# A four-layer graph network on one core: the low-rank layer centred from the scaled value and the row's sum, its scaled copies on VectorE, and the last layer in 320 and 192 columns

**Trace summary.** How to read it: one execution, slowest core, us unless ns; L and a number is a source line. 1 busy time by engine, 2 the same in 40 slices (tenths; PEclk the granted TensorE clock), 3 DMA queues, 4 the chain that set the end, 5 groups by cost and what they waited for, 6 DMA issues and landing times.

```text
span 89.1 us, 1195 instructions
## 1 busy us (share of the span) xinstructions
PE 84.8 (95%) x392; PEld 63.7 (71%) x392; DVE 63.2 (71%) x150; ACT 53.3 (60%) x106; POOL 8.0 (9%) x29
## 2 busy tenths in 40 slices
PE   5999999999999999999999999999999999999970
PEld 3684579774468888898888886688888875676830
DVE  0696999918799895979999999389996017054050
ACT  4589797789989599927798560399700006305200
POOL 6868000000000000000000000510000000000000
PEclk9999999999999999999999999999999999999999
DMA  1799999999999920000770089990000000000003
GB/s 36 264 331 273 382 405 385 390 387 384 342 267 385 356 97 4 0 0 0 203 275 0 28 293 369 368 354 0 0 0 0 7 0 0 0 0 0 0 0 118
DMA packets 8468, 14.94 MB, mean 168 GB/s; under 512 B 1036, under 2 KB 1548, under 8 KB 8463
## 3 DMA queue, kind: packets, MB, share of 16 engines
q1 hardware_dynamic: 8317, 14.74, 47.8%
q10 hardware_dynamic: 146, 0.13, 0.5%
HBM read 14.61 MB, written 0.26 MB: 167 GB/s over the span
## 4 chain that ended last, share of the span: by engine, by line
PE 93%; DVE 2%; issue 1%; ACT 0%; DVEq 0%
PE ps_t L713 17%; PE ps_o L689 5%; PE ps_g L727 4%; PE ps_b L768 4%; PE ps_a L739 4%; PE ps_s L919 2%; PE ps_o L862 2%; PE ps_o L861 2%; PE ps_s L689 2%; PE ps_a L849 2%; PE ps_o L863 2%; PE ps_a L850 2%; PE ps_a L862 2%; PE ps_a L863 2%; PE ps_o L854 2%; PE ps_a L854 2%
## 5 line engine op out<-in xcount | busy, mean ns | idle before, releaser
L496 DVE TENSOR_TENSOR w_lo<-w,w_hi 128x1024 fp32r<-128x1024 f32 x20 | 23.3, 1216 | 0.0
L320 ACT CAST w_hi<-w 128x1024 fp32r<-128x1024 f32 x20 | 19.9, 1061 | 0.6 <-DMA w<-in_conv 0.6
L713 PE MATMUL ps_t<-pair_oh,type_n 128*128 128x512 f32 x64 | 16.9, 407 | 0.0
L713 PEld LDWEIGHTS ps_t<-pair_oh,type_n 128*128 128x128 f32 x64 | 11.7, 188 | 3.0 <-issue 0.5
L478 DVE TENSOR_SCALAR pair_oh<-iota,keys 128x512 fp32r<-128x512 f32 x16 | 6.7, 478 | 0.0
L451 ACT ACTIVATE r<-r,neg_mean 128x256 f32<-128x256 f32 x1 | 0.5, 509 | 10.1 <-DVE neg_mean L654 10.1
L314 ACT ACTIVATE type_n<-type_oh,norm_hl 128x256 fp32r<-128x256 f32 x14 | 6.2, 500 | 0.4 <-DVE type_oh L483 0.4
L490 DVE TENSOR_SCALAR type_n<-iota,keys,norm_hl 128x256 fp32r<-128x256 f32 x18 | 6.2, 405 | 0.0
L303 POOL TENSOR_TENSOR r<-h_hl 128x256 f32<-128x256 f32 x2 | 1.4, 739 | 48.0 <-DVE h_hl L635 48.0
L689 PE MATMUL ps_o<-zeros 128*128 128x256 bf16 x20 | 4.4, 418 | 1.1 <-DVE zeros L507 1.1
L689 PEld LDWEIGHTS ps_o<-zeros 128*128 128x128 bf16 x20 | 2.9, 148 | 2.2 <-DVE zeros L507 1.1
(11 more groups left out here) (287 smaller groups left out, 180.1 us busy)
## 6 DMA issues: line engine op xcount, KB each, us to landing
w<-in_conv SPq DMA_DIRECT2D x10, 1024.0 KB, 11.5
wkq<-in_wkq SPq DMA_DIRECT2D x4, 256.0 KB, 3.9
wv<-in_wv SPq DMA_DIRECT2D x1, 1024.0 KB, 7.7
w<-in_w SPq DMA_DIRECT2D x1, 1024.0 KB, 7.9
bias<-in_biases SPq DMA_DIRECT2D x1, 256.0 KB, 8.5
out<-h SPq DMA_DIRECT2D x2, 128.0 KB, 1.7
rows<-in_rows SPq DMA_DIRECT2D x1, 132.0 KB
r<-in_x ACTq DMA_DIRECT2D x1, 128.0 KB, 2.4
```

Source lines behind the costliest of these rows:

```text
L320: act.copy(flat(w_hi[:, c, :]), flat(w[:, c, :])).then_inc(done, 1)
L496: dve.tensor_tensor(flat(w_lo[:, c, :]), flat(w[:, c, :]), flat(w_hi[:, c, :]).bitcast(F32), ALU.subtract).then_inc(done, 1)
L713: last = pe.matmul(ps_t[i][:], type_n[:, c % NORM_RING, j, i * P:(i + 1) * P], pair_oh[:, c, :], start=(c == 0 and j == 0), stop=(c == EC ...
```

**Old kernel.**

- time, median of 3 runs (lowest to highest): 91.4 us (90.7 to 91.75)
- the profiled execution: its own time: 90.93 us
- the profiled execution: span: 89.1 us
- granted TensorE clock, mean: 1.00
- TensorE matmul busy: 84.8 us (95%)
- VectorE busy: 63.2 us (71%)
- ScalarE busy: 53.3 us (60%)
- last matmul of layer 1 issued: 72.79 us
- the scaled copies of layer 2 on ScalarE (L459, L461): 0.31 and 0.36 us
- a table load of ScalarE (L330, L345, L382): 1.28 us each

**Computes.**

```python
# layer 2 (low rank, 64)
h = relu((x - mean(x)) / sqrt(var(x) + 1e-5))
support = ((h @ U) * s) @ Vt
x = x + relu(segment_sum(support[col] * w[:, None], row) + bias)
# layer 3 (graph convolution, 512 x 512)
h = relu((x - mean(x)) / sqrt(var(x) + 1e-5))
h = h @ W.T + b
x = x + relu(segment_sum(norm[:, None] * h[row], col))
```

**Modification.** Layer 2: the mean is no longer formed. VectorE writes `512 * x - sum` for the low half of the row, ScalarE writes `sum - 512 * x` for the high half, and the cut at zero moves into the copies behind the transposes (with a factor -1 for the high half). The squares are of the same scaled value, and the root takes an epsilon of `1e-5 * 512 * 512`, so the factor 512 cancels. The two scaled copies `low` and `low_t` move from ScalarE to VectorE. Layer 3 is centred as before; its output columns are handled as 320 and 192 from the bias matmul to the store.

```diff
+LAST = ((0, 320), (320, 512))
...
-            for i in range(2):
+            for i, (a, b) in enumerate(LAST):
                 sp.wait_ge(S["x4_ready"], i + 1)
-                sp.dma_start(out_d[:, i * HALF:(i + 1) * HALF], x4[:, i * HALF:(i + 1) * HALF]).then_inc(S["stored"], 16)
+                sp.dma_start(out_d[:, a:b], x4[:, a:b]).then_inc(S["stored"], 16)
...
-            spread_of(0, x2)
-            act.wait_ge(S["u_done"], 1)
-            act.wait_ge(S["rstd2"], 1)
-            act.activation(low[:], ps_s[:, 0:RANK], ACT.Copy, scale=rstd[:, 2:3]).then_inc(S["low_ready"], 1)
-            act.wait_ge(S["q_done"], 1)
-            act.activation(low_t[:], ps_x[0:RANK, 0:P], ACT.Copy, scale=smalls[0:RANK, S2:S2 + 1]).then_inc(S["low_t_ready"], 1)
+            act.wait_ge(S["x2_ready"], 1)
+            act.activation(cen[:, HALF:D], x2[:, HALF:D], ACT.Identity, bias=tot[:, 0, 0:1], scale=-float(D)).then_inc(S["cen2_high"], 1)
+            act.activation(squares[:], x2[:], ACT.Square, bias=tot[:, 0, 0:1], scale=-float(D), accum_out=ssq[:, 0:1]).then_inc(S["ssq2"], 1)
+            act.wait_ge(S["ssq2"], 1)
+            act.wait_ge(S["eps_ready"], 2)
+            act.activation(std[:, 2:3], ssq[:, 0:1], ACT.Sqrt, bias=eps_d[:], scale=1.0 / D).then_inc(S["std2"], 1)
...
-            act.activation(y_sb[:, 0:HALF], w3_banks[0][:, 0:HALF], ACT.Copy, scale=rstd[:, 3:4]).then_inc(S["y_low"], 1)
+            a, b = LAST[0]
+            act.activation(y_sb[:, a:b], w3_banks[0][:, 0:b - a], ACT.Copy, scale=rstd[:, 3:4]).then_inc(S["y_low"], 1)
...
+            dve.memset(eps_d[:], LN_EPS * D * D).then_inc(S["eps_ready"], 1)
...
-            center(0, x2)
+            dve.wait_ge(S["x2_ready"], 1)
+            dve.tensor_scalar(cen[:, 0:HALF], x2[:, 0:HALF], float(D), tot[:, 0, 0:1], ALU.mult, ALU.subtract).then_inc(S["cen2_low"], 1)
+            dve.wait_ge(S["cen2_turned"], 1)
+            dve.tensor_scalar(flat(cen_t[:, 0:2, :]), cen_banks[0][:, 0:HALF], 0.0, None, ALU.max).then_inc(S["cen2_t_ready"], 1)
+            dve.wait_ge(S["cen2_turned"], 2)
+            dve.tensor_scalar(flat(cen_t[:, 2:4, :]), cen_banks[1][:, 0:HALF], -1.0, 0.0, ALU.mult, ALU.max).then_inc(S["cen2_t_ready"], 1)
             dve.wait_ge(S["std2"], 1)
             dve.reciprocal(rstd[:, 2:3], std[:, 2:3]).then_inc(S["rstd2"], 1)
+            dve.wait_ge(S["u_done"], 1)
+            dve.wait_ge(S["rstd2"], 1)
+            dve.tensor_scalar(low[:], ps_s[:, 0:RANK], rstd[:, 2:3], None, ALU.mult).then_inc(S["low_ready"], 1)
+            dve.wait_ge(S["q_done"], 1)
+            dve.tensor_scalar(low_t[:], ps_x[0:RANK, 0:P], smalls[0:RANK, S2:S2 + 1], None, ALU.mult).then_inc(S["low_t_ready"], 1)
...
-            dve.tensor_scalar(y_sb[:, HALF:D], w3_banks[1][:, 0:HALF], rstd[:, 3:4], None, ALU.mult).then_inc(S["y_high"], 1)
-            for i in range(2):
-                h = slice(i * HALF, (i + 1) * HALF)
+            a, b = LAST[1]
+            dve.tensor_scalar(y_sb[:, a:b], w3_banks[1][:, 0:b - a], rstd[:, 3:4], None, ALU.mult).then_inc(S["y_high"], 1)
+            for i, (a, b) in enumerate(LAST):
                 dve.wait_ge(S["l3_done"], i + 1)
-                dve.scalar_tensor_tensor(x4[:, h], l3_banks[i][:, 0:HALF], 0.0, x3[:, h], ALU.max, ALU.add).then_inc(S["x4_ready"], 1)
+                dve.scalar_tensor_tensor(x4[:, a:b], l3_banks[i][:, 0:b - a], 0.0, x3[:, a:b], ALU.max, ALU.add).then_inc(S["x4_ready"], 1)
...
-            pe.matmul(l3_banks[0][:, 0:HALF], norm_adj[:], bias3[:, 0:HALF], start=True, stop=False)
+            pe.matmul(l3_banks[0][:, 0:LAST[0][1]], norm_adj[:], bias3[:, 0:LAST[0][1]], start=True, stop=False)
...
-            pe.matmul(l3_banks[1][:, 0:HALF], norm_adj[:], bias3[:, HALF:D], start=True, stop=False)
+            pe.matmul(l3_banks[1][:, 0:D - LAST[0][1]], norm_adj[:], bias3[:, LAST[0][1]:D], start=True, stop=False)
...
-                    last = pe.matmul(w3_banks[i][:, 0:HALF], cen_t[:, c, :], w3[:, c, h], start=(c == 0), stop=(c == DC - 1))
+                    last = pe.matmul(w3_banks[i][:, 0:b - a], cen_t[:, c, :], w3[:, c, a:b], start=(c == 0), stop=(c == DC - 1))
...
-                pe.matmul(l3_banks[i][:, 0:HALF], norm_adj[:], y_sb[:, h], start=False, stop=True).then_inc(S["l3_done"], 1)
+                pe.matmul(l3_banks[i][:, 0:b - a], norm_adj[:], y_sb[:, a:b], start=False, stop=True).then_inc(S["l3_done"], 1)
```

More of the change, by code:

```diff
@@ L185, in gnn_stack @@
         eps = sb("eps", [P, 1])
+        eps_d = sb("eps_d", [P, 1])
         std = sb("std", [P, 4])
@@ L189, in gnn_stack @@
         tot = sb("tot", [P, 2, 2])
-        neg_mean = sb("neg_mean", [P, 2])
+        neg_mean = sb("neg_mean", [P, 1])
         ssq = sb("ssq", [P, 2])
@@ L203, in gnn_stack @@
             deg_ready deg_std deg_inv norm_row_ready norm_turned norm_t_ready norm_turned2 norm_adj_ready
-            x2_ready mean2 cen2_low cen2_high cen2_turned cen2_t_ready ssq2 std2 rstd2 u_done low_ready q_done low_t_ready
+            x2_ready cen2_low cen2_high cen2_turned cen2_t_ready ssq2 std2 rstd2 u_done low_ready q_done low_t_ready
             l2_done x3_ready mean3 cen3_low cen3_high cen3_turned cen3_t_ready ssq3 std3 rstd3 w3_done y_low y_high l3_done x4_ready
@@ L445, in _ @@
                 high1(k, 1)
[L447 to L454, removed]
@@ L456, in _ @@
-            spread_of(0, x2)
-            act.wait_ge(S["u_done"], 1)
-            act.wait_ge(S["rstd2"], 1)
-            act.activation(low[:], ps_s[:, 0:RANK], ACT.Copy, scale=rstd[:, 2:3]).then_inc(S["low_ready"], 1)
-            act.wait_ge(S["q_done"], 1)
-            act.activation(low_t[:], ps_x[0:RANK, 0:P], ACT.Copy, scale=smalls[0:RANK, S2:S2 + 1]).then_inc(S["low_t_ready"], 1)
-            spread_of(1, x3)
+            act.wait_ge(S["x2_ready"], 1)
+            act.activation(cen[:, HALF:D], x2[:, HALF:D], ACT.Identity, bias=tot[:, 0, 0:1], scale=-float(D)).then_inc(S["cen2_high"], 1)
@@ new lines, in _ @@
+            act.activation(squares[:], x2[:], ACT.Square, bias=tot[:, 0, 0:1], scale=-float(D), accum_out=ssq[:, 0:1]).then_inc(S["ssq2"], 1)
+            act.wait_ge(S["ssq2"], 1)
+            act.wait_ge(S["eps_ready"], 2)
+            act.activation(std[:, 2:3], ssq[:, 0:1], ACT.Sqrt, bias=eps_d[:], scale=1.0 / D).then_inc(S["std2"], 1)
+            act.wait_ge(S["mean3"], 1)
+            act.wait_ge(S["x3_ready"], 2)
+            act.activation(cen[:, HALF:D], x3[:, HALF:D], ACT.Relu, bias=neg_mean[:]).then_inc(S["cen3_high"], 1)
@@ L464, in _ @@
+            act.activation(squares[:], x3[:], ACT.Square, bias=neg_mean[:], accum_out=ssq[:, 1:2]).then_inc(S["ssq3"], 1)
+            act.wait_ge(S["ssq3"], 1)
+            act.activation(std[:, 3:4], ssq[:, 1:2], ACT.Sqrt, bias=eps[:], scale=1.0 / D).then_inc(S["std3"], 1)
             act.wait_ge(S["rstd3"], 1)
             act.wait_ge(S["w3_done"], 1)
-            act.activation(y_sb[:, 0:HALF], w3_banks[0][:, 0:HALF], ACT.Copy, scale=rstd[:, 3:4]).then_inc(S["y_low"], 1)
+            a, b = LAST[0]
@@ L647, in _ @@
                 low1(k, 1)
[L649 to L658, removed]
-                for i in range(2):
-                    dve.wait_ge(S[turned], i + 1)
-                    dve.tensor_copy(flat(cen_t[:, 2 * i:2 * i + 2, :]), cen_banks[i][:, 0:HALF]).then_inc(S[t_ready], 1)
@@ L663, in _ @@
-            dve.wait_ge(S["conv1_done"], 1)
-            dve.scalar_tensor_tensor(x2[:], ps_a[:], 1.0, x1[:], ALU.mult, ALU.add,
-                                     accum_out=tot[:, 0, 0:1]).then_inc(S["x2_ready"], 2)
-            center(0, x2)
+            dve.wait_ge(S["conv1_done"], 1)
+            dve.scalar_tensor_tensor(x2[:], ps_a[:], 1.0, x1[:], ALU.mult, ALU.add, accum_out=tot[:, 0, 0:1]).then_inc(S["x2_ready"], 1)
+            dve.wait_ge(S["x2_ready"], 1)
+            dve.tensor_scalar(cen[:, 0:HALF], x2[:, 0:HALF], float(D), tot[:, 0, 0:1], ALU.mult, ALU.subtract).then_inc(S["cen2_low"], 1)
@@ L673, in _ @@
                                          accum_out=tot[:, 1, i:i + 1]).then_inc(S["x3_ready"], 1)
-            center(1, x3)
+            dve.wait_ge(S["x3_ready"], 2)
+            dve.tensor_scalar(neg_mean[:], tot[:, 1, 0:1], tot[:, 1, 1:2], -1.0 / D, ALU.add, ALU.mult).then_inc(S["mean3"], 1)
+            dve.wait_ge(S["mean3"], 1)
+            dve.tensor_scalar(cen[:, 0:HALF], x3[:, 0:HALF], neg_mean[:], 0.0, ALU.add, ALU.max).then_inc(S["cen3_low"], 1)
+            for i in range(2):
+                dve.wait_ge(S["cen3_turned"], i + 1)
+                dve.tensor_copy(flat(cen_t[:, 2 * i:2 * i + 2, :]), cen_banks[i][:, 0:HALF]).then_inc(S["cen3_t_ready"], 1)
             dve.wait_ge(S["std3"], 1)
```

**Estimate beforehand.** From layer 1's end, one chain of small dependent steps between TensorE, VectorE and ScalarE was taken to bound the kernel. Terms 0 - 0.03 + 0.03 + 0.25, about 0.25 us of 91.4, gave 91.15 us, range 90.4 to 91.7.

**Outcome.** Run time stayed within half a per cent, down by 0.49%.

The changed kernel takes 90.62 us (median of 15 runs, 90.2 to 91.36), the kernel before 91.09 us (15 runs, 90.56 to 91.75). The ratio is 0.9951, 95% interval 0.9927 to 0.9975: 0.2 to 0.7 us less, about 0.45 us.

What follows compares the result with a forecast made beforehand.

Steps and rivals of the forecast that it cites:

- The terms of the tail: Behind layer 3's weight matmuls, 192 columns for 256: scaling sheds about 0.07 us, two matmuls 0.11, last addition 0.07; gain about 0.25.
- The larger first piece: Last layer: ScalarE's 320 columns are ready long before they are needed, so they cost nothing.
- The store: End of the last layer: the second store is smaller but mostly waits; no gain counted.
- Centring layer 2: Layer 2 without the mean: 0 to 0.02 us gained, as TensorE is still in four filler matmuls until the transposes.
- copies with one more operation: Layer 2, two copies behind the transposes: 0 to 0.06 us lost on the first, 0.03 in the sum.
- fillers would eat most of the gain: Layer 2: centred half ready at 74.56 us, but four fillers from 74.17 let the transposes in only at 74.62.
- the dropped mean and its handover: Layer 2 centring: dropping the mean, 0.15 us plus its handover, makes the low half ready about 0.19 us sooner.
- The scaled copies: Copies moved to VectorE: perhaps 0.03 and 0.05 us faster than ScalarE's 0.31 and 0.36; net gain 0 to 0.1 us.
- the first copy's gain: First scaled copy, perhaps 0.03 us: lost, since bias matmuls ahead of its consumer take 0.49 us and grow about 0.1.
- The second gain: Second scaled copy, perhaps 0.05 us: may come through, since the bias matmuls behind shrink from 0.63 us by about 0.1.
- The feared table load: ScalarE's Identity needs another table than the square root: two 1.28 us loads in the chain, about 93.5 us; held unlikely.

**Why the prediction was right, and what it mis-sized.**

**The direction and the main cause were right.** The forecast was 91.15 us, 90.4 to 91.7, within 1% of before, and about 0.25 us gained. The changed kernel took 90.62 us against 91.09. The main cause of the gain is that the last piece of the last layer has 192 columns in place of 256: from the start of layer 3's weight products to the end of the last addition 5.27 us in place of 5.50. The split alone, in the kernel before, gave 5.26 us and 90.79 us against 91.06 (ratio 0.9964, 0.9927 to 1.0000); turned round, with 320 columns last, it gave 5.74 us and was slower than before (ratio 1.0052, 1.0010 to 1.0095). The range itself was little at risk: it would have held with no gain at all, so the terms below say more about the forecast than the total does.

**The terms of the tail were right.** The tail is what follows the last weight products: VectorE scales the last piece, two matmuls aggregate it, and VectorE adds it to the result. The forecast said 0.07 us for the scaling, 0.11 for the two matmuls, 0.07 for the addition, 0.25 in all. The distances are 0.54 to 0.47 us from the start of the scaling to the matmuls, 0.74 to 0.63 from these to the start of the addition, and 0.42 to 0.36 for it: 0.24 in all. The Trainium skill, "VectorE: DVE Perf Modes", sections "Why PSUM operands drop a tier" and "Specifications", has float32 work on PSUM at one element per cycle of 0.96 GHz, so by an estimate from these figures 64 columns would be 67 ns; the trace agrees, with about 67 ns per 64 columns at both VectorE steps (551 to 417 ns and 491 to 358 ns from 320 to 192 columns). The larger first piece cost nothing, as forecast: ScalarE had its 320 columns ready at 84.61 us, and they were wanted at 85.12.

**The store was mis-sized.** The prediction gave the smaller second store nothing ("it mostly waits"). Behind the last addition the span went on for 2.11 to 2.19 us in three traces with 256 columns last, and for 2.04 to 2.07 in three with 192; with the stores alone back at 256 columns it was 2.16, and the issuing queue's wait for the landing 1.4 us in place of 1.3. So a quarter less data in the last store was worth about 0.1 us. Most of a store's time did not depend on its size: from issue to landing it took 1.7 us for 192 and for 256 columns and 1.8 for 320, as rounded. The Trainium skill, "DMA: Bandwidth & Descriptors", section "Latency and other measured facts", puts the fixed cost of a DMA at about 2 us, most of it the round trip of the receipt from the target memory. The whole store measured less than that here, and no run shows what its fixed part is spent on.

**Centring layer 2: what held TensorE back was misread, and the gain mis-sized by a little.** The change drops the forming of the mean ahead of the centring. The forecast was 0 to 0.02 us gained, because four filler matmuls were taken to hold TensorE until the time at which its transposes started anyway, and up to 0.06 us lost (0.03 in the sum) for copies with one more operation. It gained 0.07 us: the products with U, the first ones behind the transposes, start 2.81 us behind the last matmul of layer 1, in place of 2.88. The copies cost no more with the limit at zero in them, 424 and 415 ns, against 425 and 415 for the plain copies of the same shape. And before the change it was not the fillers that the transposes waited for. With two fillers in place of four the kernel before started them 1.83 us behind the last matmul of layer 1, as with four; TensorE's weight load only waited 0.34 us for VectorE instead. With the centred half there in time, the fillers let the weight load of the first transpose in at 1.72 us, beside the last filler matmul, which is 0.11 us sooner than VectorE had let it in.

**That fillers would eat most of the gain was right.** The centred half was ready 1.51 us behind the last matmul of layer 1 in place of 1.77, 0.26 us sooner, and only 0.07 us of it came through. With two fillers in place of four the changed kernel's last addition ended another 0.19 us sooner (13.71 in place of 13.90), which is the rest. Of the 0.26 us, 0.19 are the dropped mean and its handover, as forecast. The other 0.06 to 0.07 us are there because VectorE's addition that ends layer 1 starts 0.42 to 0.43 us behind that matmul in the five traces with the new layer 2, and 0.49 to 0.50 in the three with the old one; why is open.

**The scaled copies were worth nothing.** Two small copies that scale the low-rank products moved from ScalarE to VectorE. The forecast was 0 to 0.1 us, and 0.03 in the sum: the first copy's gain was to be lost behind bias matmuls, the second's might come through. They are 0.03 and 0.02 us faster on VectorE (284 and 341 ns, against 313 and 362). But from the products with U to those with Vt, with both copies between them, it took 2.48 us before and 2.49 after, and 2.49 with the copies moved and 256 columns everywhere. When the first copy ends, TensorE is still in the bias matmuls: with 320 columns there its product starts 0.20 us behind the copy's end. The second gain did not come through either: with 192 columns in the bias matmuls behind, it took 0.89 us from that product to the products with Vt with the second copy on VectorE, and 0.88 with it on ScalarE. The 0.11 us that the wider bias pair costs comes back behind, where the pair has 192 columns, as forecast.

**The feared table load did not come.** The way to a slower kernel was that ScalarE's identity function would need another table than the square root, two loads of 1.28 us each; on top of 91.15 us they would have given 93.7 us, where the forecast wrote 93.5. The changed kernel has three table loads of ScalarE, as before, at the same three instructions, and none in layer 2. The Trainium skill, "ScalarE: Activation LUTs", section "Table sets: the hidden batching unit", says that cheap functions such as identity are in every set; the trace agrees.

**The sum.** 0.24 (tail) + 0.10 (store) + 0.07 (centring) + 0 (copies) is about 0.4 us, against 0.25 forecast and 0.2 to 0.7 measured; the traces of the two kernels differ by 0.37 us from the last matmul of layer 1 to the end of the span (16.31 and 15.94). The forecast had the tail in full and the other 0.17 us at nothing. The absolute forecast was off by more, as it started from a median of 91.4 us over 3 runs; over 15 runs the kernel before takes 91.09.

**What to carry to other kernels.**

At the end of a program, where nothing is left to overlap, price the last piece of every step and the last store: here 64 columns fewer were worth 0.23 us of steps and about 0.1 us of store, while the larger first piece hid. When a dependency is taken off a chain, look at what stands ahead of the consumer in its own engine's order: filler and bias matmuls that were sized to the old wait hold the gain back (here 0.19 of 0.26 us), and have to be shortened with it. When an effect is smaller than the scatter of the part ahead of it, measure distances from a common event in the traces.

**What was not expected of the hardware.**

Groups of instructions (line, engine, operation | busy us, mean ns of one | idle before), of the kernel before:

```profile
L661 DVE COPY r<-ps_t 128x256 f32<-128x256 f32 x4 | 1.5, 420 | 1.1 <-PE ps_t L698 1.1
L679 DVE TENSOR_SCALAR r<-ps_x,rstd 128x256 f32<-128x256 f32 x1 | 0.5, 485 | 3.5 <-PE ps_x L919 3.5
L656 DVE TENSOR_SCALAR neg_mean<-tot 128x1 f32<-128x1 f32 x1 | 0.2, 214 | 0.0
L654 DVE TENSOR_SCALAR neg_mean<-tot 128x1 f32<-128x1 f32 x1 | 0.2, 153 | 0.0
```

and of the changed kernel:

```profile
L654 DVE TENSOR_SCALAR r<-ps_t 128x256 f32<-128x256 f32 x1 | 0.4, 424 | 0.7 <-PE ps_t L699 0.7
L656 DVE TENSOR_SCALAR r<-ps_t 128x256 f32<-128x256 f32 x1 | 0.4, 415 | 0.0
```

An operation of VectorE from PSUM with one or two constants takes as long as a plain copy of the same shape (424 and 415 ns, against 420 on average, for 128 x 256 float32), while a scaling by a per-partition operand takes 485 ns. The same step shows on a single column in SBUF: 214 ns for the mean that takes a per-partition operand, 153 for the one with a constant alone. So in these traces such an operand costs about 60 to 65 ns an instruction.

The start of the same last matmul of layer 1 wanders from 72.79 to 73.54 us between traces, more than the whole change is worth.
